# Turning fp16 halves of the attention probabilities by a DMA crossbar transpose in place of TensorE, in both attention stages of a two-layer transformer

## Chip, cores and metric

One core of a Trainium2 chip runs the whole program. The metric is the device time of one execution in microseconds (us), lower is better. The kernel before takes 863.03 us (median of 3 runs, 861.01 to 864.79).

## What is computed

The reference sends x (4 batches of 256 rows, width 256) through two layers. Layer 0 is a 16-head cross attention on 64 context rows and a quantised feed-forward. Layer 1 is an attention over 64 context rows and the 256 rows themselves, and a block with a second attention and a mixture of 4 experts. The two attentions of layer 1 are what the change touches:

```python
# _L1_xattn_ref: 16 heads of 128, 4 key/value heads, keys = 64 context rows, then 256 rows, causal
scores = jnp.einsum('blhd,bmhd->bhlm', q, k_full) * scale + mask
probs = jax.nn.softmax(scores, axis=-1)
out = jnp.einsum('bhlm,bmhd->blhd', probs, v_full)
return out.reshape(B, L, NUM_HEADS * HEAD_DIM) @ wo
# _L1_ffn_ref, its _attention: 16 heads of 128, causal, 256 rows
probs = jax.nn.softmax(scores.astype(jnp.float32), axis=-1).astype(q.dtype)
out = jnp.einsum('bhqk,bhkd->bhqd', probs, v)
```

## The kernel before

The program is five blocks, one after the other with a barrier between them (`PARTS`). Two of them matter here: the **context attention** (`layer1_ctx_attention`, about 110 to 455 us of the span) and the **self attention** (`layer1_attention`, about 480 to 787 us). Each works through 64 **slots**: n counts 16 groups (batch by group of four heads), j the four heads in a group, and k = 4n + j is the slot's number. Every engine has its own program, in which `slots(n, first, last)` writes out four slots in a fixed order; the order of the work is that written order, and engines are tied by counting semaphores only (`s[...]`; `done(eng, sem, count)` is a wait that is left out where the count is not positive). The fp32 operands of every matmul are held as an fp16 high half and an fp16 low half (value minus high half), and multiplied in three passes (`PASSES`).

For the probabilities of slot k, the before kernel does the following, with P = 128:

- `score` (TensorE, L855 and L1407) fills a PSUM bank with 128x512 scores (context: 192 columns for the first 128 rows, 320 for the second) or 128x384 (self: 128 and 256).
- `row_max` (VectorE), `exponent` (ScalarE, L991 and L1503) write unnormalised probabilities to `prob` in fp32 and their sums to `row_sum`; `row_inv` (VectorE) takes the reciprocal.
- The normalisation is shared: `prob_norm` (ScalarE, L999 and L1511) scales the first row block, the second instruction of `row_inv` (VectorE, L1142 and L1619) the other, in place.
- `prob_turn` (TensorE, L870 and L1420) turns four (context) or three (self) fp32 blocks of 128x128 into PSUM.
- `prob_hi` (ScalarE, L1006 and L1518) copies them from PSUM to `probT` as high halves, `prob_lo` (VectorE, L1149 and L1626) subtracts to get the low halves.
- `attend` (TensorE, L882 and L1432) multiplies the values with `probT`: 12 matmuls in the context attention, 6 in the self attention. `out_hi` (ScalarE, L1022 and L1525) and `out_lo` (VectorE, L1155 and L1632) split its result, and `out_project` (TensorE) takes it one slot later.

TensorE's slot k of the self attention is: turn probabilities k, score k+1, `turn` of queries and keys k+2, `out_project` k-1, `attend` k, and `project` k+4 (24 matmuls). In the context attention it is: score k+1, turn probabilities k, then parts of the next group's keys and values in the first three slots, `q_turn`, `out_project`, `q_project`, `attend` k.

Beside this, the two stages prepare weights of later blocks. SP (the queue that issues DMAs) loads the fp32 pieces of the next group (four of 128 KB in the context attention, two of 64 KB in the self attention) as soon as all pieces of the group before are split; ScalarE (`piece_hi`, L1016, at the very end of its slot, behind `out_hi` and `q_squares` L975, and in a group's first slot behind `group_out` L1028 too) and GpSimd (`split_piece`, L1264 to L1267, semaphore `wlo`) split one piece in each slot of the context attention. In the self attention GpSimd alone splits two pieces, in the first two slots of a group.

## Time and profile before

| | before |
|---|---|
| median of 3 runs | 863.03 us (861.01 to 864.79) |
| profiled execution | 863.91 us, its span 861.9 us |
| busy share PE / DVE / ACT / POOL | 83% / 84% / 64% / 62% |
| mean granted TensorE clock | 0.958 |
| DMA traffic | 23.55 MB, 27 GB/s over the span |

The span is what the profile covers of one execution; about 2 us lie around it. PE is TensorE's matmuls, PEld its weight loads, DVE VectorE, ACT ScalarE, POOL GpSimd, SPq the queue of SP. Shares are means over stages with different limits, so they are read stage by stage below.

### The profile page before, as it was taken

The numbers are of one execution on the slowest core, as the hardware profiler recorded it, in microseconds if no ns is written. First come the engines' busy times: TensorE is split into PE (matmuls) and PEld (weight loads), VectorE is DVE, ScalarE is ACT, GpSimd is POOL, SyncE is SP. The second block draws the span as 40 slices with busy tenths as digits, with TensorE's granted clock in tenths as the row PEclk, the third lists the DMA queues.
The fourth block names the chain that finished last, engine by engine and source line by source line (L and its number), as shares of the span: only waits on it lengthen the run. The fifth ranks groups of instructions, "written<-read, shape, count | busy, mean of one in ns | idle before, by whom it ended". The sixth has DMA issues, their size and how long they took to land. (4 is left out here: it accounts for less than half of the span.)

```text
span 861.9 us, 26122 instructions
## 1 busy us (share of the span) xinstructions
PE 717.2 (83%) x7472; PEld 597.1 (69%) x7472; DVE 721.6 (84%) x1855; ACT 551.0 (64%) x1683; POOL 534.5 (62%) x662
## 2 busy tenths in 40 slices
PE   2243379999999999999974799999999999994777
PEld 1032267777777777777753688888888888883455
DVE  5987678888888888888877899999999999996587
ACT  4551258887778877788863466666666666673623
POOL 4641156777776766677753877777777777774232
PEclk9997699999999999999997999999999999996789
DMA  8300100000000000000004000000000000000000
GB/s 295 97 1 13 32 2 26 25 24 24 24 24 24 24 24 24 24 24 24 24 25 111 2 14 7 6 6 6 6 6 12 6 6 6 6 7 25 1 22 29
DMA packets 32270, 23.55 MB, mean 27 GB/s; under 512 B 6768, under 2 KB 30448, under 8 KB 31728
## 3 DMA queue, kind: packets, MB, share of 16 engines
q1 hardware_dynamic: 32240, 23.17, 9.2%
q8 instruction: 16, 0.26, 0.1%
q14 instruction: 14, 0.11, 0.0%
HBM read 22.11 MB, written 1.05 MB: 27 GB/s over the span
## 5 line engine op out<-in xcount | busy, mean ns | idle before, releaser
L1377 PE MATMUL ps<-w_fqkv,hT 128*128 (+1 forms) x768 | 141.9, 277 | 5.5 <-DVE vpair L1583 4.0
L1380 PE MATMUL ps<-w_fqkv,hT 128*128 (+1 forms) x768 | 136.7, 222 | 0.0
L1711 POOL TENSOR_TENSOR rope_a<-qk_raw,tab_cos 128x512 f32<-128x512 f32 x64 | 81.6, 1276 | 44.5 <-DVE qk_raw L1576 42.6
L1718 POOL TENSOR_TENSOR rope_a<-rope_a,rope_b 128x512 f32<-128x512 f32 x64 | 81.5, 1273 | 34.8 <-DVE rope_b L1593 34.8
L1377 PEld LDWEIGHTS ps<-w_fqkv,hT 128*128 (+1 forms) x768 | 76.0, 99 | 17.2 <-DVE vpair L1583 3.6
L991 ACT ACTIVATE prob<-ps,exp_bias,small 128x192 f32<-128x192 f32 (+1 forms) x128 | 71.2, 560 | 18.9 <-DVE exp_bias L1132 16.9
L1241 POOL TENSOR_TENSOR rope_b<-rope_b 128x256 f32<-128x256 f32 x64 | 46.7, 729 | 50.7 <-DVE rope_b L1116 50.7
L1380 PEld LDWEIGHTS ps<-w_fqkv,hT 128*128 (+1 forms) x768 | 76.1, 99 | 2.4 <-issue 0.2
L882 PE MATMUL ps<-probT,vpair 128*128 128x128 f16 (+1 forms) x768 | 64.1, 233 | 11.8 <-DVE probT L1149 10.3
L882 PEld LDWEIGHTS ps<-probT,vpair 128*128 (+1 forms) x768 | 52.8, 98 | 20.4 <-DVE probT L1149 18.0
L1503 ACT ACTIVATE prob<-ps,neg_max 128x128 f32<-128x128 f32 (+1 forms) x128 | 52.8, 417 | 16.5 <-DVE neg_max L1608 15.5
L855 PE MATMUL ps<-kT,qkT 128*128 (+2 forms) x576 | 63.2, 238 | 0.0
L1495 ACT ACTIVATE qkT<-ps 128x512 f16<-128x512 f32 x64 | 38.2, 597 | 38.9 <-PE ps L1393 38.9
L1593 DVE TENSOR_TENSOR rope_b<-qk_raw,tab_sin 128x512 f32<-128x512 f32 x64 | 60.5, 945 | 0.0
L1576 DVE SCALAR_TENSOR_TENSOR qk_raw<-w_xkv,ps 128x512 f32<-128x512 f32 x64 | 43.7, 683 | 18.3 <-PE ps L1380 16.0
L895 PE MATMUL ps<-w_xo,oT 128*128 (+1 forms) x384 | 53.4, 274 | 1.9 <-DVE oT L1155 0.9
L824 PE MATMUL ps<-w_xq_moe,hT 128*128 (+1 forms) x768 | 54.5, 220 | 0.0
L1446 PE MATMUL ps<-w_fo,oT 128*128 (+1 forms) x384 | 53.0, 275 | 1.1 <-DVE oT L1632 1.1
L1128 DVE TENSOR_REDUCE neg_max<-ps 128x1 f32<-128x192 f32 (+1 forms) x128 | 47.8, 415 | 1.8 <-PE ps L855 0.4
L824 PEld LDWEIGHTS ps<-w_xq_moe,hT 128*128 (+1 forms) x768 | 48.2, 98 | 1.4
L1229 POOL TENSOR_TENSOR small<-small,neg_half 128x2 f32<-128x2 f32 x64 | 45.3, 708 | 5.0
L212 PE MATMUL ps<-const,xn 128*128 128x128 f32 x72 | 16.9, 425 | 37.7 <-DVE xn L203 21.5
(225 smaller groups left out, 2267.6 us busy)
## 6 DMA issues: line engine op xcount, KB each, us to landing
w_fo<-in_L_xattn_wq SPq DMA_DIRECT2D x2, 1024.0 KB, 10.5
w_fo<-in_L_xattn_wo SPq DMA_DIRECT2D x2, 1024.0 KB, 5.6
piece<-in_L_ffn_wq SPq DMA_DIRECT2D x16, 128.0 KB, 2.2
piece<-in_L_ffn_wk SPq DMA_DIRECT2D x16, 128.0 KB, 2.2
piece<-in_L_ffn_wv SPq DMA_DIRECT2D x16, 128.0 KB, 2.3
piece<-in_L_ffn_wo SPq DMA_DIRECT2D x16, 128.0 KB, 2.3
piece<-in_L_ffn_we SPq DMA_DIRECT2D x32, 64.0 KB, 1.8
x<-in_x SPq DMA_DIRECT2D x1, 1024.0 KB, 5.8
```

The costliest lines, as they stand in the source:

```text
L824: last = nc.tensor.matmul(q_rows[j % 2][:, P * t:P * t + P], hT[:, a, c, bass.ds(b * S + t * P, P)], m.w_xq[:, w, c, bass.ds(h * HD, HD)], ...
L855: last = nc.tensor.matmul(bank(2, at, at + width), m.qkT[:, j % 2, a, P * t:P * t + P], m.kT[:, n % 2, w, k0:k0 + width], start=False, sto ...
L882: last = nc.tensor.matmul(ps_o[:, o0:o0 + w_], m.vpair[:, n % 2, a, t], m.probT[:, j % 2, w, p0:p0 + w_], start=(t == 2 and i == 0), stop= ...
L895: last = nc.tensor.matmul(bank(5, 256 * t, 256 * t + 256), m.oT[:, j % 2, a, P * t:P * t + P], m.w_xo[:, w, h], start=(j == 0 and i == 0 a ...
L991: nc.scalar.activation(m.prob[:, j % 2, a0:a1], bank(2, a0, a1), ACT.Exp, bias=m.exp_bias[:, j % 2, t:t + 1], scale=rq[:, j, t:t + 1], acc ...
L1377: nc.tensor.matmul(bank(j % 2, 256 * t, 256 * t + 256), rows, m.w_fqkv[:, w, c, 0:2, bass.ds(h * HD, HD)], start=(c == 0 and i == 0), stop ...
L1380: last = nc.tensor.matmul(bank(2, P * t, P * t + P), rows, m.w_fqkv[:, w, c, 2, bass.ds(h * HD, HD)], start=(c == 0 and i == 0), stop=(c = ...
L1446: last = nc.tensor.matmul(bank(6, 256 * t, 256 * t + 256), m.oT[:, j % 2, a, P * t:P * t + P], m.w_fo[:, w, h], start=(j == 0 and i == 0 a ...
L1503: nc.scalar.activation(m.prob[:, j % 2, a0:a1], bank(4, a0, a1), ACT.Exp, bias=m.neg_max[:, j % 2, t:t + 1], accum_out=m.row_sum[:, j % 2, ...
L1593: nc.vector.tensor_tensor(by_half(m.rope_b[:, j % 2]), by_half(qk_raw[j % 2])[:, :, ::-1, :], m.tab_sin[:].rearrange("p t k (a d) -> p (t ...
L1711: nc.gpsimd.tensor_tensor(m.rope_a[:, j % 2], qk_raw[j % 2], m.tab_cos[:].rearrange("p t k d -> p t (k d)"), ALU.mult).then_inc(s["ra"], 1)
L1718: nc.gpsimd.tensor_tensor(m.rope_a[:, j % 2], m.rope_a[:, j % 2], m.rope_b[:, j % 2], ALU.add).then_inc(s["rope"], 1)
```

## The change

In both attention stages:

- `prob_norm` and the scaling in `row_inv` are gone. `prob_hi` now scales `prob` by `inv_sum` and writes the high halves of both row blocks, not turned, into a new buffer `prob_pair` (two ScalarE instructions in place of two); `prob_lo` computes scale times `prob` minus the high half into the same buffer's second part (two VectorE instructions in place of two).
- `prob_turn` is gone from TensorE. SP gets `turn_prob`: it waits for both low halves of slot k, and for `attend` of slot k-2, and issues one `dma_start_transpose` that writes the turned halves to `probT`, 128x1024 fp16 elements (256 KB) in the context attention and 128x768 (192 KB) in the self attention. `attend` waits for its landing (`turned`).
- `prob_lo` of slot k+1 now stands behind `out_lo` of slot k on VectorE.
- SP's loads are woven between the transposes. In the context attention one piece is loaded behind each transpose, and ahead of it SP waits until that slot's piece is split (`wlo`); each piece has a semaphore of its own. In the self attention the two loads stand behind the third transpose of a group.

```diff
+            def turn_prob(n, j):
+                k = 4 * n + j
+                sp.wait_ge(s["plo"], 2 * k + 2)
+                sp.sem_inc(s["pT"], 1)
+                done(sp, s["o"], k - 1)
+                sp.sem_inc(s["pT"], 1)
+                sp.dma_start_transpose(m.probT[:, j % 2], m.prob_pair[:, j % 2]).then_inc(s["turned"], 16)
+
+            def slots(n, last):
+                for j in range(4):
+                    turn_prob(n, j)
+                    if not last:
+                        sp.wait_ge(s["wlo"], 4 * n + j + 1)
+                        sp.sem_inc(s["piece_free"], 1)
+                        load(n + 1, j)
...
             def attend(n, j):
                 k = 4 * n + j
-                pe.wait_ge(s["plo"], k + 1)
-                pe.wait_ge(s["phi"], k + 1)
+                pe.wait_ge(s["turned"], 16 * (k + 1))
...
-            def prob_norm(n, j):
+            def prob_hi(n, j):
 
                 k = 4 * n + j
                 act.wait_ge(s["inv"], k + 1)
-                nc.scalar.activation(m.prob[:, j % 2, 0:192], m.prob[:, j % 2, 0:192], ACT.Copy,
-                                     scale=m.inv_sum[:, j % 2, 0:1]).then_inc(s["norm0"], 1)
-
-            def prob_hi(n, j):
-                k = 4 * n + j
-                act.wait_ge(s["pT"], k + 1)
-                done(act, s["o"], k - 1)
-                nc.scalar.activation(m.probT[:, j % 2, 0], ps_pT, ACT.Copy).then_inc(s["phi"], 1)
+                done(act, s["turned"], 16 * (k - 1))
+                for t, (a0, a1) in enumerate(((0, 192), (192, 512))):
+                    nc.scalar.activation(m.prob_pair[:, j % 2, a0:a1], m.prob[:, j % 2, a0:a1], ACT.Copy,
+                                         scale=m.inv_sum[:, j % 2, t:t + 1]).then_inc(s["phi"], 1)
...
             def prob_lo(n, j):
                 k = 4 * n + j
-                dve.wait_ge(s["phi"], k + 1)
-                nc.vector.tensor_tensor(m.probT[:, j % 2, 1], ps_pT, m.probT[:, j % 2, 0],
-                                        ALU.subtract).then_inc(s["plo"], 1)
+                for t, (a0, a1) in enumerate(((0, 192), (192, 512))):
+                    dve.wait_ge(s["phi"], 2 * k + t + 1)
+                    nc.vector.scalar_tensor_tensor(out=m.prob_pair[:, j % 2, 512 + a0:512 + a1], in0=m.prob[:, j % 2, a0:a1],
+                                                   scalar=m.inv_sum[:, j % 2, t:t + 1],
+                                                   in1=m.prob_pair[:, j % 2, a0:a1], op0=ALU.mult,
+                                                   op1=ALU.subtract).then_inc(s["plo"], 1)
...
                     out_lo(n, j)
+                    if not (last and j == 3):
+                        prob_lo(n + (j + 1) // 4, (j + 1) % 4)
```

The self attention's edits have the same form, with 128 and 256 columns, `probT[:, j % 2, 0:6]` as the destination and this order on SP:

```diff
+                for j in range(4):
+                    turn_prob(n, j)
+                    if j == 2 and not last:
+                        sp.wait_ge(s["wlo"], 2 * n + 2)
+                        sp.sem_inc(s["piece_free"], 1)
+                        load(n + 1)
```

**SP in the context attention's loop.** Before, the body of the loop is the four loads of a group, behind one wait:

```order
L779 DMA piece<-in_L_ffn_wq 128x2x128
L779 DMA piece<-in_L_ffn_wk 128x2x128
L779 DMA piece<-in_L_ffn_wv 128x2x128
L781 ISA
L781 DMA piece<-in_L_ffn_wo 128x256
```

Now, of the first two slots of the body:

```order
L789 DMA_TRANSPOSE probT<-prob_pair 128x8x128
L795 REGISTER_ALU
L778 ISA
L778 DMA piece<-in_L_ffn_wq 128x2x128
L785 ISA
L789 DMA_TRANSPOSE probT<-prob_pair 128x8x128
L795 REGISTER_ALU
L778 DMA piece<-in_L_ffn_wk 128x2x128
```

Each load now stands between two transposes (the `ISA` rows ahead of it, L778 with its wait on `wlo`, belong to it), so a transpose can't be issued before the load ahead of it has been.

**VectorE in the self attention's loop**, one slot. Before:

```order
L1626 TENSOR_TENSOR probT<-ps,probT 128x384
L77 ISA
L1608 TENSOR_REDUCE neg_max<-ps 128x1 x2
L1600 TENSOR_TENSOR qkT<-ps,qkT 128x512
L1593 TENSOR_TENSOR rope_b<-qk_raw,tab_sin 128x512
L1613 REGISTER_ALU
L1616 RECIPROCAL inv_sum<-row_sum 128x2
L1619 TENSOR_SCALAR prob,norm_sum<-prob,inv_sum 128x256
L1632 ISA
L1632 SCALAR_TENSOR_TENSOR oT<-ps,fcols,oT 128x256
```

Now (L1604 is `row_max`, L1596 the low halves of queries and keys, L1589 the rope, L1612 the reciprocal, L1627 `out_lo`, L1618 `prob_lo`):

```order
L1604 TENSOR_REDUCE neg_max<-ps 128x1 x2
L1596 TENSOR_TENSOR qkT<-ps,qkT 128x512
L1589 TENSOR_TENSOR rope_b<-qk_raw,tab_sin 128x512
L1609 REGISTER_ALU
L1612 RECIPROCAL inv_sum<-row_sum 128x2
L1627 ISA
L1627 SCALAR_TENSOR_TENSOR oT<-ps,fcols,oT 128x256
L1617 REGISTER_ALU
L1618 SCALAR_TENSOR_TENSOR prob_pair<-prob,inv_sum,prob_pair 128x128
L1618 SCALAR_TENSOR_TENSOR prob_pair<-prob,inv_sum,prob_pair 128x256
```

The subtraction for slot k that stood ahead of `row_max` is gone, and two instructions for slot k+1 stand behind `out_lo` of slot k, the one that reads `attend` of slot k.

## Rows read from the trace of the kernel before

**Rows 1.** the page: busy us and share of the span, instructions

```profile
PE 717.2 (83%) x7472; PEld 597.1 (69%) x7472; DVE 721.6 (84%) x1855; ACT 551.0 (64%) x1683; POOL 534.5 (62%) x662
```

**Rows 2.** windows: us, busy us (instructions) by engine, granted clock, DMA share, GB/s

```profile
80.00:90.00 10.00, 3.73 (x16) 2.08 (x16) 8.32 (x17) 0.00 (x0) 0.37 (x1) 0.62 0.00 0
...
200.00:300.00 100.00, 95.44 (x1082) 79.28 (x1080) 84.16 (x252) 80.15 (x301) 70.17 (x114) 1.00 0.10 26
600.00:700.00 100.00, 99.90 (x1075) 88.17 (x1073) 92.83 (x232) 68.54 (x196) 74.67 (x80) 1.00 0.02 7
```

**Rows 3.** line views of L1149 and L1626: ns min/median/max, first to last start

```profile
L1149 DVE TENSOR_TENSOR probT<-ps,probT x64: 676/678/693, 120.4 to 448.7; 128x512 f16<-128x512 f32 x64
...
L1626 DVE TENSOR_TENSOR probT<-ps,probT x64: 546/548/558, 485.1 to 783.4; 128x384 f16<-128x384 f32 x64
```

**Rows 4.** timeline of VectorE, context attention: start us, us (one prob_lo each slot)

```profile
288.26 0.68 DVE L1149 TENSOR_TENSOR probT<-ps,probT 128x512 f16<-128x512 f32 x1
...
295.35 0.68 DVE L1149 TENSOR_TENSOR probT<-ps,probT 128x512 f16<-128x512 f32 x1
...
309.36 0.68 DVE L1149 TENSOR_TENSOR probT<-ps,probT 128x512 f16<-128x512 f32 x1
```

**Rows 5.** timeline, first slot of a group of the context attention: start us, us

```profile
312.19 1.00 PE L882 MATMUL ps<-probT,vpair 128*128 128x256 f16 x12
...
313.23 0.38 ACT L1022 ACTIVATE oT<-ps 128x256 f16<-128x256 f32 x1 [0.28 <-PE ps L882]
...
313.54 0.28 ACT L975 ACTIVATE xn<-ps 128x128 f32<-128x128 f32 x1
...
313.65 0.42 DVE L1155 TENSOR_TENSOR oT<-ps,oT 128x256 f16<-128x256 f32 x1 [0.59 <-ACT oT L1022]
...
314.05 0.60 ACT L1028 ACTIVATE qk_raw<-ps 128x512 f32<-128x512 f32 x1
...
314.53 0.42 ACT L1016 ACTIVATE w_fqkv<-piece 128x256 f32 x1
...
315.83 0.67 POOL L1267 TENSOR_TENSOR w_fqkv<-xn,w_fqkv 128x256 f32 x1 [0.22 <-POOL xn L1264]
```

**Rows 6.** timeline of one attend of the self attention

```profile
691.76 0.66 PE L1432 MATMUL ps<-probT,vpair 128*128 128x256 f16 x6
```

**Rows 7.** line view with shapes kept apart: xcount | busy us, mean ns | idle before

```profile
L1626 DVE TENSOR_TENSOR probT<-ps,probT 128x384 f16<-128x384 f32 x64 | 35.1, 549 | 2.6 <-ACT probT L1518 2.6
...
L870 PEld LDWEIGHTS ps<-const,prob 128*128 128x128 f32 x256 | 30.9, 141 | 5.6 <-ACT prob L999 3.1
...
L1632 DVE SCALAR_TENSOR_TENSOR oT<-ps,fcols,oT 128x256 f16<-128x256 f32 x64 | 30.8, 481 | 1.7 <-ACT oT L1525 1.7
L1619 DVE TENSOR_SCALAR_CACHE_REDUCE prob<-prob,inv_sum 128x256 f32<-128x256 f32 x64 | 30.7, 480 | 2.3
L1525 ACT ACTIVATE oT<-ps,fcols 128x256 f16<-128x256 f32 x64 | 30.2, 472 | 1.8 <-PE ps L1432 1.8
...
L1511 ACT ACTIVATE prob<-prob,inv_sum 128x128 f32<-128x128 f32 x64 | 25.7, 402 | 18.3 <-DVE inv_sum L1616 16.8
...
L1420 PEld LDWEIGHTS ps<-const,prob 128*128 128x128 f32 x192 | 19.9, 141 | 12.1 <-ACT prob L1511 11.8
```

**Rows 8.** timeline of SP: start us, us that issuing one load takes

```profile
310.93 0.42 SPq L779 DMA_DIRECT2D piece<-in_L_ffn_wk  x1
```

**Rows 9.** DMA issues: xcount, KB each, median us from issue to landing

```profile
piece<-in_L_ffn_wq SPq DMA_DIRECT2D x16, 128.0 KB, 2.2
...
piece<-in_L_ffn_we SPq DMA_DIRECT2D x32, 64.0 KB, 1.8
...
w_fqkv<-in_L_ffn_weight SPq DMA_DIRECT2D x1, 256.0 KB, 2.9
```

**Rows 10.** DMA view of the window 600:700

```profile
DMA packets 1440, 0.66 MB, mean 7 GB/s; under 512 B 160, under 2 KB 1440, under 8 KB 1440
...
q1 hardware_dynamic: 1440, 0.66, 2.3%
```

More of the change, by code:

```diff
@@ L760, in layer1_ctx_attention @@
     s_nw, s_tab, s_pre = sem("x1_nw"), sem("x1_tab"), sem("x1_pre")
-    K = ("q", "sq", "rq0", "rq", "ra", "rb", "rope", "qT", "qhi", "qlo", "score", "max", "bias", "exp", "inv", "norm0", "norm1",
-         "pT", "phi", "plo", "o", "ohi", "olo", "wo", "wo_out", "x",
+    K = ("q", "sq", "rq0", "rq", "ra", "rb", "rope", "qT", "qhi", "qlo", "score", "max", "bias", "exp", "inv", "phi", "plo", "pT", "turned", "piece_free", "o", "ohi", "olo", "wo", "wo_out", "x",
          "k", "v", "ksq", "rk0", "rk", "ka", "kb", "krope", "vhi", "vlo", "kT", "khi", "klo",
-         "load", "wfull", "whi", "wlo")
+         "wfull", "whi", "wlo")
     s = {k: sem("x1_" + k) for k in K}
+    s_load = [sem(f"x1_load{i}") for i in range(4)]
     N = B * G
@@ L775, in _, with load @@
                 sp.dma_start(norm_w[:, i], m.io[k].partition_broadcast(P)).then_inc(s_nw, 16)
-            def load(n):
-                for i, k in enumerate(("wq", "wk", "wv")):
-                    sp.dma_start(m.piece[:, i].rearrange("p (c d) -> p c d", c=C),
-                                 wf[k][:, :, bass.ds(n * HD, HD)]).then_inc(s["load"], 16)
-                sp.dma_start(m.piece[:, 3], wf_o[:, n]).then_inc(s["load"], 16)
-            load(0)
-            with sp.Fori(1, N) as n:
-                sp.wait_ge(s["wlo"], 4 * n)
-                load(n)
+            def load(n, j):
+                if j < 3:
+                    sp.dma_start(m.piece[:, j].rearrange("p (c d) -> p c d", c=C),
+                                 wf[("wq", "wk", "wv")[j]][:, :, bass.ds(n * HD, HD)]).then_inc(s_load[j], 16)
+                else:
+                    sp.dma_start(m.piece[:, 3], wf_o[:, n]).then_inc(s_load[3], 16)
+            def turn_prob(n, j):
[13 more added lines that the diff above has]
+            for j in range(4):
+                load(0, j)
+            slots(0, False)
+            with sp.Fori(1, N - 1) as n:
+                slots(n, False)
+            slots(N - 1, True)
         @block.tensor
@@ L1031, in slots @@
                 for j in range(4):
-                    prob_hi(n, j)
                     if j != 0 and not (last and j >= 2):
@@ L1064, in _ @@
             exponent(0, 0)
-            prob_norm(0, 0)
+            prob_hi(0, 0)
             q_squares(0, 3)
@@ L1206, in _ @@
             row_inv(0, 0)
+            prob_lo(0, 0)
             slots(0, True, False)
@@ L1349, in load, with turn_prob, slots @@
                     sp.dma_start(m.piece[:, i, 0:P], w[:, n // 2, bass.ds((n % 2) * P, P)]).then_inc(s["load"], 16)
+            def turn_prob(n, j):
+                k = 4 * n + j
+                sp.wait_ge(s["plo"], 2 * k + 2)
+                sp.sem_inc(s["pT"], 1)
+                done(sp, s["o"], k - 1)
+                sp.sem_inc(s["pT"], 1)
+                sp.dma_start_transpose(m.probT[:, j % 2, 0:6], m.prob_pair[:, j % 2, 0:768]).then_inc(s["turned"], 16)
+            def slots(n, last):
+                for j in range(4):
+                    turn_prob(n, j)
[3 more added lines that the diff above has]
+                        load(n + 1)
             load(0)
-            with sp.Fori(1, N) as n:
-                sp.wait_ge(s["wlo"], 2 * n)
-                load(n)
+            slots(0, False)
+            with sp.Fori(1, N - 1) as n:
+                slots(n, False)
+            slots(N - 1, True)
             with nc.allow_non_contiguous_dma(reason="feature vectors, one number per partition"):
@@ L1410, in score @@
                 last.then_inc(s["score"], 1)
-            def prob_turn(n, j):
-                k = 4 * n + j
-                pe.wait_ge(s["norm0"], k + 1)
-                pe.wait_ge(s["norm1"], k + 1)
-                done(pe, s["phi"], k)
-                done(pe, s["plo"], k)
-                for at in (0, 128, 256):
-                    last = nc.tensor.transpose(bank(5, at, at + P), m.prob[:, j % 2, at:at + P], m.ident)
-                last.then_inc(s["pT"], 1)
             def attend(n, j):
                 k = 4 * n + j
-                pe.wait_ge(s["plo"], k + 1)
-                pe.wait_ge(s["phi"], k + 1)
+                pe.wait_ge(s["turned"], 16 * (k + 1))
                 done(pe, s["ohi"], k)
@@ L1453, in slots @@
                 for j in range(4):
-                    prob_turn(n, j)
                     if not (last and j == 3):
@@ L1557, in _ @@
             exponent(0, 0)
-            prob_norm(0, 0)
+            prob_hi(0, 0)
             slots(0, True, False)
@@ L1651, in slots @@
                     out_lo(n, j)
+                    if not (last and j == 3):
+                        prob_lo(n + (j + 1) // 4, (j + 1) % 4)
             def inner_stream(first):
@@ L1695, in _ @@
             row_inv(0, 0)
+            prob_lo(0, 0)
             slots(0, True, False)
```

87 lines of the change are left out of this document (32 added, 55 removed).

## The prediction

> **What bounds the kernel now.** I read the page's busy shares first [rows 1]: TensorE 83%, VectorE 84%, nobody full. That is a mean over stages, so the windows come next [rows 2]. From 600 to 700 us (self attention) TensorE is busy 99.9 of 100 us and VectorE 92.8; from 200 to 300 us (context attention) 95.4 and 84.2. Both stages are bound by throughput: TensorE has no gap that a late operand makes. The granted clock is 1.00 in both. DMA engines are busy 2% and 10%.
>
> The slot lengths come from the start of `prob_lo`, once per slot, 64 times per stage [rows 3]: 448.7 - 120.4 = 328.3 us for 63 steps of the context attention (mean 5.21), 783.4 - 485.1 = 298.3 us for 63 of the self attention (4.735). Within a group of the context attention the slots differ [rows 4]: four take 309.36 - 288.26 = 21.10 us, the first 295.35 - 288.26 = 7.09, since TensorE makes keys and values there, which leaves 14.0 for the other three.
>
> **What the change takes off.** TensorE loses three fp32 turns in a self slot and four in a context slot, at 141 ns of weight load each [rows 7]: 0.42 and 0.56 us. VectorE in the self attention loses 0.48 (scaling) and 0.55 (subtraction) and gains a 128x256 instruction at the 0.48 of L1632 and a 128x128 one, which I estimate at 0.35 to 0.40 [rows 7]: about 0.2 saved. ScalarE has two instructions for two. If nothing waited, the self slot could fall to about 4.4 (4.735 less 0.42 gives 4.3, VectorE's 93% of 4.735 less 0.2 gives 4.2, and some gaps stay): 63 x 0.335 = 21 us. The context attention could gain up to 63 x 0.56 = 35 us.
>
> **What it puts on the path.** Before, `prob_turn`, `prob_hi` and `prob_lo` of slot k+1 needed nothing of `attend` k. Now `prob_lo` k+1 stands behind `out_lo` k on VectorE, SP turns only after it, and `attend` k+1 waits for the landing. So attend k, its split, the subtraction, the transpose and attend k+1 form a loop: a slot can't be shorter than the loop. Write L for the time from issue to landing. Hops between engines count 0.05 each (1.04 from attend's start to `out_hi`'s, with 1.00 of attend [rows 5]).
>
> Self attention: attend 0.66 [rows 6]; `out_hi` 0.47, of which 0.37 until the next ScalarE instruction can start (rows follow each other with 0.1 overlap, 313.23 + 0.38 against 313.54 [rows 5]); `prob_hi` of 128 columns 0.40, 0.30 of it effective, and of 256 columns 0.47 as L1525; second `prob_lo` 0.48 as L1632 [rows 7]; four hops 0.2. Sum 2.48, say **2.5 + L**. The scores, maxima and exponents of the next slot don't lengthen this: they are ahead of attend k in the program of TensorE and done while it waits. The two loads stand behind the third transpose, and their issue (0.42 each [rows 8]) ends long before the fourth is wanted: nothing.
>
> Context attention, by values: 1.04, `out_hi` to `out_lo` 313.65 - 313.23 = 0.42, `out_lo` 0.34 effective [rows 5], two `prob_lo` 0.3 and 0.55, hops 0.15: 2.8 + L. But SP also waits for `wlo` and issues a load between two transposes, and that path is longer: 1.04, `out_hi` 0.31, `q_squares` 314.05 - 313.54 = 0.51, `piece_hi` 0.42, GpSimd's subtraction 0.67 [rows 5], load issue 0.42 [rows 8] plus 0.03, hops 0.15: **3.55 + L**. The first slot of a group has `group_out` ahead of `piece_hi`, 0.60 more [rows 5]. A group is 4 x 3.55 + 0.6 + 4 L = 14.8 + 4 L.
>
> **L is the unknown**; no row shows a transpose, or an SBUF to SBUF transfer. Ordinary loads land in 1.8 us (64 KB), 2.2 (128 KB) and 2.9 (256 KB) [rows 9]. From below, a transpose that costs as a copy of its bytes takes 2.9 for 256 KB and, between the rows, 2.5 for 192 KB. A turned block of 128 fp16 has rows of 256 B, so I also count packets: 1440 packets took 2.3% of 16 engines in 100 us, 36.8 / 1440 = 0.026 us each [rows 10]. The 64 KB load has 128 rows, 8 per DMA engine, 0.2 us, so 1.6 is fixed. 1024 packets of 256 B are 64 per engine: 1.6 + 64 x 0.026 = 3.2; 768 give 2.8. From above I double a packet's price, since a packet must be scattered over 128 partitions: 4.9 and 4.1. I take the middle between counted and doubled, nearer to the packet rows than to the byte rows because of the small pieces: L = 4.0 and 3.4.
>
> The Trainium skill, "Advanced Engine Details and Errata", X-Bar Transpose (TRN2), says that transposes by DMA run as fast as ordinary ones; by it L would be 2.9 and 2.5, which is the second case below. No run here shows it yet.
>
> **The sum.** Context attention: 15.75 groups x (14.8 + 16.0) = 485 us for 328: +157. Self attention: 63 x 5.9 = 372 for 298: +73. In each stage the first `attend` also waits for a whole L in place of turn, copy and subtraction, 2 us more: +4. Sum +234. The profiled execution took 863.91 us, so 1098; the median of the runs is 0.9 lower, and I forecast **1097 us**. With the doubled packet it is +213 + 117 + 6: about 1200. The case's own range is 1030 to 1200.
>
> **Rivals.**
> 1. *A copy's price.* L = 2.9 and 2.5: 15.75 x 26.4 = 416, +88; 63 x 5.0 = 315, +17; fills +3: 971 us. For it: the time grows by bytes between 64 and 256 KB [rows 9], and no HBM is involved. Against: the loads' packets are two to four times longer.
> 2. *Slow crossbar.* A packet costs three times the row, L = 6.6 and 5.3: 15.75 x 41.2 = 649, +321; 63 x 7.8 = 491, +193; fills +9: 1386 us.
> 3. *TensorE's clock falls.* It would now wait some 3 us in each context slot. From 80 to 90 us it was busy 3.7 of 10 us and was granted 0.62, between its levels of 1.2 and 2.4 GHz [rows 2]. At the lower level `attend`, which is on the loop, would double: 63 x (1.0 + 0.66) = +105, 1202 us. Against: it would still be busy over half of the time.
> 4. *The other side, the landing is hidden.* If a transpose between two SBUF buffers lands in 1.0, the loop is shorter than the engines' work in the self attention (3.5 against 4.4, -21 us), and in the context attention three slots take 4.55, the first keeps its 7.09: 20.7 x 15.75 = 326, -2. Time 841 us. It decides at L = 1.5 or so: there three context slots take 5.05, 7.09 + 15.15 = 22.2, 350 us, +22, which the 21 of the self attention pay back, and the time does not change. For it: all rows read HBM. Against: 1.6 us is fixed in the smallest piece load [rows 9, 10].
>
> The Trainium skill, "VectorE: DVE Perf Modes", The three transpose paths, has 1309 ns for one 128x128 block through the DMA crossbar and 390 ns on TensorE, and its rules for kernel authors advise TensorE where PSUM will do as the destination. One block at that price would already stand near the break-even of rival 4, and eight blocks go in one transfer here. The trace of before agrees that TensorE's turn is cheap in the pipeline (141 ns of weight load each [rows 7]).
>
> **Chances.** Forecast 0.50; copy's price 0.20; slow crossbar 0.13; clock 0.07; no change 0.03; landing hidden 0.07. A measurement of this kernel can tell 0.5% from no change, 4 us. Faster 0.07, same 0.03, slower 0.90. The range leaves out rival 4, the no-change case and the slow tail: 955 to 1290 us.
>
> **What would show it.** In the profile of the changed kernel: L1149's and L1626's successors once per 7.7 us in the context and 5.9 us in the self attention; TensorE's busy share in both windows at 55 to 75%, with its idle time ahead of `attend` and ended by the DMA; transposes at 4.0 and 3.4 us to landing; SP in the context attention released by GpSimd's `wlo` last, in the self attention by VectorE's `prob_lo`; granted clock near 1.00 there; other stages as long as before. I am wrong if TensorE stays above 95% busy in the self attention (rival 4), if slots lengthen though L is short (another wait), or if the loop without L isn't 3.55 and 2.5.

## The result, and the profile after

The changed kernel takes 1100.2 us (median of 4 runs, 1098.6 to 1100.8) against 862.6 us of the kernel before on the same chip: 1.275 times as long, with a 95% interval of 1.272 to 1.278. The profiled execution took 1100.22 us, its span 1098.0 us, the mean granted clock was 0.893. By profiled executions that is 1100.2 - 863.9 = +236.3 us.

The page, busy us and shares, to be read beside [rows 1]:

```profile
PE 717.5 (65%) x7024; PEld 582.9 (53%) x7024; DVE 696.6 (63%) x1727; ACT 546.3 (50%) x1683; POOL 546.0 (50%) x662
```

GpSimd is busy 12 us longer than before, TensorE as long (with 448 matmuls fewer), VectorE 25 us shorter. So nearly all of the 236 us are waiting. The windows of context and self attention, columns as in [rows 2]:

```profile
200.00:300.00 100.00, 65.59 (x681) 53.04 (x680) 51.80 (x164) 54.66 (x206) 47.32 (x78) 0.89 0.24 51
...
750.00:850.00 100.00, 75.52 (x816) 65.39 (x816) 76.56 (x171) 53.51 (x158) 63.38 (x66) 1.00 0.18 38
```

TensorE is down from 95.4 to 65.6 us of 100 in the context attention and from 99.9 to 75.5 in the self attention. The table of waits of TensorE, VectorE and GpSimd names the cause (us in total, times, longest):

```profile
DVE oT L1152 <- ACT oT L1022: 193.2, 64, 5.5
PE ps L886 <- DMA probT<-prob_pair: 131.2, 64, 4.5
...
PE ps L1434 <- DMA probT<-prob_pair: 98.1, 63, 5.9
```

L886 and L1434 are `attend`: once per slot TensorE runs dry until the transpose lands. The first row is `out_lo`, which waits for the same chain one step later.

For the length of a slot I take `out_lo` (L1152 and L1627), once per slot, and for the transposes their own line views (ns of the issue min/median/max, first to last start, and the time to landing):

```profile
L1152 DVE TENSOR_TENSOR oT<-ps,oT x64: 423/425/427, 126.5 to 610.1; 128x256 f16<-128x256 f32 x64
```

```profile
L1627 DVE SCALAR_TENSOR_TENSOR oT<-ps,fcols,oT x64: 458/484/485, 651.3 to 1023.5; 128x256 f16<-128x256 f32 x64
```

```profile
L789 SPq DMA_TRANSPOSE probT<-prob_pair x64: 1231/1241/2284, 121.0 to 604.8; - x64
...
DMA to landing us min/median/max: 3.0/3.1/4.7
```

```profile
L1354 SPq DMA_TRANSPOSE probT<-prob_pair x64: 1211/1212/1754, 646.8 to 1019.1; - x64
...
DMA to landing us min/median/max: 2.7/2.7/2.9
```

Context slots: 483.6 / 63 = 7.68 us. Self slots: 372.2 / 63 = 5.91 us. The same lines of before span 123.8 to 450.9 and 488.3 to 785.7, so the stages account for +156.5 and +74.8 us, and 5 us are left for their starts and ends. Both stage terms of the prediction (+157, +73) are met. L is not: 3.1 and 2.7 us, not 4.0 and 3.4. So the loop without L must be longer than predicted by nearly as much: 7.68 - 3.1 = 4.58 and 5.91 - 2.7 = 3.21.

Where it is longer, the timeline shows link by link. A slot of the context attention (start us, us), rows of the loop alone:

```profile
320.47 1.00 PE L886 MATMUL ps<-probT,vpair 128*128 128x256 f16 x12 [1.57 <-DMA probT<-prob_pair]
...
321.51 0.38 ACT L1022 ACTIVATE oT<-ps 128x256 f16<-128x256 f32 x1 [1.06 <-PE ps L886]
...
321.81 0.28 ACT L980 ACTIVATE xn<-ps 128x128 f32<-128x128 f32 x1
...
322.33 0.41 ACT L1016 ACTIVATE w_fqkv<-piece 128x256 f32 x1
...
323.01 0.67 POOL L1265 TENSOR_TENSOR w_fqkv<-xn,w_fqkv 128x256 f32 x1 [0.87 <-ACT w_fqkv L1016]
...
323.85 0.38 SPq L778 DMA_DIRECT2D piece<-in_L_ffn_wk  x1
...
324.52 1.24 SPq L789 DMA_TRANSPOSE probT<-prob_pair  x1
...
327.63 1.78 PE L886 MATMUL ps<-probT,vpair 128*128 128x256 f16 x12 [2.10 <-DMA probT<-prob_pair]
```

The links are the predicted ones: `attend`, `out_hi`, `q_squares`, `piece_hi`, GpSimd's subtraction, the load, the transpose. From start to start they take 1.04, 0.30, 0.52, 0.68, 0.84, 0.67 and 3.11. The first three are as predicted. The next three (`piece_hi`, GpSimd, the load) hold 0.26, 0.17 and 0.25 us more than the 0.42, 0.67 and 0.42 that the prediction priced for their work, and it had 0.18 for all three of these hops: +0.5. The last row shows the other part: this `attend` took 1.78 us, not 1.00. Its window (columns as in [rows 2]):

```profile
327.60:329.50 1.90, 1.87 (x16) 1.69 (x17) 0.00 (x0) 0.27 (x2) 1.50 (x3) 0.50 0.00 0
```

The granted clock was 0.50, the lower of TensorE's two levels (1.2 GHz, the other is 2.4), after TensorE had stood for 2.10 us. Twelve of the 64 attends took 1.78 us, all at this clock. Over the stage (130 to 610 us, granted clock 0.86) they were busy 75.2 / 63 = 1.19 us each, in the kernel before (127 to 450 us, clock 1.00) 62.7 / 63 = 0.99: +0.2 a slot, or 13 us.

The same in the self attention, with the rope and GpSimd's row ahead of it:

```profile
708.55 1.26 POOL L1723 TENSOR_TENSOR h<-h,xn 128x512 f32 x1
...
708.69 1.67 DVE L1589 TENSOR_TENSOR rope_b<-qk_raw,tab_sin 128x512 f32<-128x512 f32 x1
...
709.59 0.67 PE L1434 MATMUL ps<-probT,vpair 128*128 128x256 f16 x6 [1.60 <-DMA probT<-prob_pair]
...
710.39 0.47 ACT L1522 ACTIVATE oT<-ps,fcols 128x256 f16<-128x256 f32 x1 [1.20 <-PE ps L1434]
...
711.03 0.48 DVE L1627 SCALAR_TENSOR_TENSOR oT<-ps,fcols,oT 128x256 f16<-128x256 f32 x1 [0.59 <-ACT oT L1522]
...
711.43 0.89 DVE L1618 SCALAR_TENSOR_TENSOR prob_pair<-prob,inv_sum,prob_pair 128x128 f16<-128x128 f32 x2
...
712.48 1.24 SPq L1354 DMA_TRANSPOSE probT<-prob_pair  x1
...
715.27 0.67 PE L1434 MATMUL ps<-probT,vpair 128*128 128x256 f16 x6 [1.34 <-DMA probT<-prob_pair]
```

0.80, 0.64, 0.40, 1.05 and 2.79, 5.68 in all. The path runs over VectorE, `out_lo` and then both `prob_lo` in series, not over ScalarE's two `prob_hi` and the last `prob_lo`; in the whole stage `prob_lo` waits 0.5 us for `prob_hi` (the first row by shape below). The rope took 1.67 us beside a GpSimd instruction, where its neighbour a slot later takes 0.68; both of its sources lie in SBUF. `prob_lo` now has two SBUF sources as well, and by shape (xcount | busy us, mean ns):

```profile
L1618 DVE SCALAR_TENSOR_TENSOR prob_pair<-prob,inv_sum,prob_pair 128x128 f16<-128x128 f32 x64 | 42.7, 668 | 0.6 <-ACT prob_pair L1514 0.5
...
L1618 DVE SCALAR_TENSOR_TENSOR prob_pair<-prob,inv_sum,prob_pair 128x256 f16<-128x256 f32 x64 | 31.6, 494 | 0.0
```

The smaller one is the slower: its fastest takes 340 ns, its mean 668. That was nowhere in the prediction, and became the main finding of the later experiments.

### The profile page after: what moved, and what is told of

It is laid out like the page before. It is cut to its first block and busy times, and to the rows that moved or that the text cites. A ratio compares the mean times of both kernels' runs of the same rounds, so it can differ in the third digit from the quotient of the medians.

```text
span 1098.0 us, 25740 instructions
## 1 busy us (share of the span) xinstructions
PE 717.5 (65%) x7024; PEld 582.9 (53%) x7024; DVE 696.6 (63%) x1727; ACT 546.3 (50%) x1683; POOL 546.0 (50%) x662
## 3 DMA queue, kind: packets, MB, share of 16 engines
HBM read 22.11 MB, written 1.05 MB: 21 GB/s over the span
## 5 line engine op out<-in xcount | busy, mean ns | idle before, releaser
L886 PE MATMUL ps<-probT,vpair 128*128 128x128 f16 (+1 forms) x768 | 76.6, 256 | 131.2 <-DMA probT<-prob_pair 131.2
L1152 DVE TENSOR_TENSOR oT<-ps,oT 128x256 f16<-128x256 f32 x64 | 27.2, 425 | 193.2 <-ACT oT L1022 193.2
L886 PEld LDWEIGHTS ps<-probT,vpair 128*128 (+1 forms) x768 | 59.2, 107 | 148.7 <-DMA probT<-prob_pair 119.9
L1434 PE MATMUL ps<-probT,vpair 128*128 128x256 f16 (+1 forms) x384 | 44.7, 255 | 98.1 <-DMA probT<-prob_pair 98.1
L1434 PEld LDWEIGHTS ps<-probT,vpair 128*128 128x128 f16 x384 | 30.6, 100 | 118.8 <-DMA probT<-prob_pair 116.0
L1627 DVE SCALAR_TENSOR_TENSOR oT<-ps,fcols,oT 128x256 f16<-128x256 f32 x64 | 31.0, 484 | 83.0 <-ACT oT L1522 83.0
L873 PE MATMUL ps<-kT,qkT 128*128 (+2 forms) x576 | 76.4, 278 | 0.0
L1022 ACT ACTIVATE oT<-ps 128x256 f16<-128x256 f32 x64 | 24.5, 383 | 99.8 <-PE ps L886 99.8
L1618 DVE SCALAR_TENSOR_TENSOR prob_pair<-prob,inv_sum,prob_pair 128x128 f16<-128x128 f32 (+1 forms) x128 | 69.4, 581 | 0.6 <-ACT prob_pair L1514 0.5
L1006 ACT ACTIVATE prob_pair<-prob,inv_sum 128x192 f16<-128x192 f32 (+1 forms) x128 | 57.8, 499 | 23.3 <-DVE inv_sum L1138 23.3
L1522 ACT ACTIVATE oT<-ps,fcols 128x256 f16<-128x256 f32 x64 | 30.3, 473 | 73.6 <-PE ps L1434 73.6
L1265 POOL TENSOR_TENSOR w_fqkv<-xn,w_fqkv 128x256 f32 (+1 forms) x48 | 33.1, 689 | 65.9 <-ACT w_fqkv L1016 65.8
```

The lines of the kernel that those rows point to most:

```text
L873: last = nc.tensor.matmul(bank(2, at, at + width), m.qkT[:, j % 2, a, P * t:P * t + P], m.kT[:, n % 2, w, k0:k0 + width], start=False, sto ...
L886: last = nc.tensor.matmul(ps_o[:, o0:o0 + w_], m.vpair[:, n % 2, a, t], m.probT[:, j % 2, 4 * w + p0:4 * w + p1:2] if t == 2 else m.probT[ ...
L1006: nc.scalar.activation(m.prob_pair[:, j % 2, a0:a1], m.prob[:, j % 2, a0:a1], ACT.Copy, scale=m.inv_sum[:, j % 2, t:t + 1]).then_inc(s["ph ...
L1434: last = nc.tensor.matmul(bank(7, o0, o0 + w_), vbuf[j][:, a, t], m.probT[:, j % 2, 3 * w + p0:3 * w + p1], start=first, stop=(t == 1 and ...
L1618: nc.vector.scalar_tensor_tensor(out=m.prob_pair[:, j % 2, 384 + a0:384 + a1], in0=m.prob[:, j % 2, a0:a1], scalar=m.inv_sum[:, j % 2, t:t ...
```

## The experiments

**Theory.** The time is the loop over attend, split, subtraction, transpose and landing; it can be shortened link by link, or broken by attending later. **Rivals:** the transposes load the memory or the clock falls, whatever the order is; or an engine, VectorE above all, would bind right behind the loop. All ratios are to the kernel before, times are medians. Slot lengths are `out_lo`'s first to last start over 63.

### 1. SP's order (sp_behind)

Context attention alone: SP issues transpose k+1 first, then waits for `wlo` of slot k and loads.

```diff
                 for j in range(4):
                     turn_prob(n, j)
-                    if not last:
-                        sp.wait_ge(s["wlo"], 4 * n + j + 1)
-                        sp.sem_inc(s["piece_free"], 1)
-                        load(n + 1, j)
+                    if j > 0:
+                        if not last:
+                            reload(n, j - 1)
+                    elif not first:
+                        reload(n - 1, 3)
```

> Context attention only: SP issues the transpose of slot k+1 first and does its wait for the split piece and the load of slot k behind it. If SP's wait for the piece sets the loop there (attend, split, squares, piece_hi, GpSimd's subtraction, load issue, transpose), the loop falls back to the path by values: 1.26 + 0.41 + 0.34 + 0.87 + 0.16 + 3.1 + 0.1 = 6.2 us a slot instead of 7.68, and the program to about 1010 us. By the sums of the prediction alone (3.55 against 2.8) it would save 0.75 a slot, 47 us, 1053. If the path by values is the one that ends last already, nothing changes: 1100. The self attention stays at 5.9 a slot in all cases.

Measured: 1038.0 us, ratio 1.201 [1.198, 1.204]. Context slots 421.5 / 63 = 6.69, self slots 5.91 as in the changed kernel. The waits of SP, first of the changed kernel, then of this one:

```profile
SPq L796 <- POOL w_fqkv L1265: 249.3, 45, 7.3
SPq L796 <- POOL w_fo L1265: 76.8, 15, 5.8
```

```profile
SPq L786 <- DVE prob_pair L1150: 308.0, 64, 28.0
```

SP had been released by GpSimd's split 60 times; now it is by `prob_lo` each time. Two waits that lie in one queue without having to do with each other cost 1.0 us a slot, 62 us. It is the path that the prediction put first, and its length over the value path (predicted 0.75 a slot, 0.9 with `group_out`) is about right. The 1053 us by the sums of the prediction was the nearer forecast; the value path re-measured from the changed kernel, 6.2 us and 1010 us in all, was too short, as its slots take 6.69.

### 2. The order on VectorE (lo_first, lo_first_sp)

`prob_lo` of slot k+1 ahead of `out_lo` of slot k (in the self attention `prob_hi` ahead of `out_hi` too), so that the transpose no longer needs attend k. Two transposes can then be under way, so `turned` becomes two semaphores, by parity of j.

```diff
-                    out_lo(n, j)
                     if not (last and j == 3):
                         prob_lo(n + (j + 1) // 4, (j + 1) % 4)
+                    out_lo(n, j)
```

> Both stages: the halves of slot k+1 are made ahead of the split of slot k's output on VectorE (and on ScalarE in the self attention), with two completion semaphores by slot parity so that two transposes may be in flight. If the loop attend, out_lo, prob_lo, transpose, attend is the cause of the self attention's 5.9 us slots, they fall to 4.5 to 5.0 us (then scores to attend, 7.4 us over two slots, or the engines bound them): 57 to 90 us less. The context attention keeps its 7.7 us, since SP still waits for the piece behind attend. Sum 1010 to 1045 us. Rival: if it is the load on the DMA or engine time that makes the slot, nothing falls: 1100.

> Both edits together. Loop theory: in the context attention neither values nor SP tie the transpose of slot k+1 to attend of slot k any more, so its slots fall to what the engines need, 4.7 to 5.3 us, and the self attention's to 4.5 to 5.0. Sum 845 to 920 us. Rival (the latency is paid per slot whatever the order, or transposes disturb each other when two are in flight): stays above 1000 us.

Measured: alone 1085.0 us, ratio 1.255 [1.251, 1.259], slots 7.62 and 5.69. With SP's order of experiment 1 as well 981.0 us, ratio 1.134 [1.131, 1.136], slots 375.9 / 63 = 5.97 and 5.73. By itself the edit gives 15 us, on top of SP's order 57 us: in the context attention SP's path hid it (7.68 to 7.62, against 6.69 to 5.97). Both expectations missed: slots of 4.5 to 5.0 us were wanted in the self attention, and 1010 to 1045 and 845 to 920 us in all. The rival of the second, over 1000 us, isn't met either. In the self attention of the second TensorE still waits for the landing:

```profile
PE ps L1442 <- DMA probT<-prob_pair: 69.8, 59, 5.9
```

The transpose is issued in the same slot as its attend, and what TensorE does in between is shorter than the path through the landing.

### 3. The crossbar against a copy (plain_copy)

The transposes are replaced with ordinary DMAs of the same bytes between the same buffers. Left out is the turning.

```diff
-                sp.dma_start_transpose(m.probT[:, j % 2], m.prob_pair[:, j % 2]).then_inc(s["turned"], 16)
+                sp.dma_start(m.probT[:, j % 2], m.prob_pair[:, j % 2].rearrange("p (b q) -> p b q", b=8)).then_inc(s["turned"], 16)
```

> The transpose is replaced by an ordinary DMA of the same bytes from prob_pair to probT in both stages, which leaves out the turning of the probabilities; all waits and the order stay. If a transpose costs what a copy of its bytes costs, landing stays at 3.1 and 2.7 us, slots at 7.7 and 5.9, and the time at 1100 us. If the small rows and the turning are what makes it long, landing falls to about 2.2 us, slots by 0.9 and 0.5 us, and the time to about 1012 us.

Measured: 1044.0 us, ratio 1.208 [1.204, 1.211]; slots 446.0 / 63 = 7.08 and 353.9 / 63 = 5.62. The page's DMA issues (xcount, KB each, us to landing):

```profile
probT<-prob_pair SPq DMA_DIRECT2D x64, 256.0 KB, 2.3
probT<-prob_pair SPq DMA_DIRECT2D x64, 192.0 KB, 2.1
```

The crossbar costs 0.8 and 0.6 us of landing (3.1 and 2.7 against 2.3 and 2.1), and 56 us of the 236. The slots give back 0.60 and 0.29 us of it, and the 1012 us expected missed; where the rest went was not traced. 180 us of the loss stay with a plain copy, so most of it isn't the crossbar's: it is having a DMA, its landing and SP's order in the loop at all. The packets of the changed kernel, from 200 to 300 us, with 13 transposes in it:

```profile
DMA packets 16880, 5.11 MB, mean 51 GB/s; under 512 B 13936, under 2 KB 16880, under 8 KB 16880
```

The trace has 13,312 packets of 256 B among them, 1024 for each transpose as the prediction counted, at 21 ns in the mean: 64 on each of 16 engines make 1.4 us of the 3.1. In plain_copy a 256 KB copy is 128 packets of 2 KB at 85 ns, 8 on each engine, 0.7 us. The difference is about the 0.8 us of landing. The Trainium skill, "Advanced Engine Details and Errata", X-Bar Transpose (TRN2), has transposes as fast as ordinary DMAs; these landings at 256 and 192 KB disagree with it by a third.

### 4. Each transpose in two (halves_apart)

On top of sp_behind the high halves are turned by a transpose of their own as soon as ScalarE has written them, the low halves by a second one.

```diff
-                sp.wait_ge(s["plo"], 2 * k + 2)
+                sp.wait_ge(s["phi"], 2 * k + 2)
...
-                sp.dma_start_transpose(m.probT[:, j % 2], m.prob_pair[:, j % 2]).then_inc(s["turned"], 16)
+                sp.dma_start_transpose(m.probT[:, j % 2, 0:4], m.prob_pair[:, j % 2, 0:512]).then_inc(s_turned[0][j % 2], 16)
+                sp.wait_ge(s["plo"], 2 * k + 2)
...
+                sp.dma_start_transpose(m.probT[:, j % 2, 4:8], m.prob_pair[:, j % 2, 512:1024]).then_inc(s_turned[1][j % 2], 16)
```

> sp_behind (1038 us) with each transpose cut in two: the high halves are turned as soon as ScalarE has written them, the low halves (128 KB and 96 KB) behind prob_lo; only the second lies on the loop. If landing goes by size (3.1 us at 256 KB, 2.7 at 192 KB, so 0.4 for 64 KB), the second lands in 2.3 and 2.1 us and the slots lose 0.8 and 0.6 less some waiting for SP's issue (1.2 us each): 960 to 990 us. If the time is fixed per transfer, or SP's issue of the first delays the second, nothing is won: 1030 us or more.

Measured: 1025.0 us, ratio 1.188 [1.185, 1.191]; context slots 405.6 / 63 = 6.44 (6.69 without the cut), self slots 376.8 / 63 = 5.98 (5.91). A line view of the second transpose in the context attention:

```profile
L793 SPq DMA_TRANSPOSE probT<-prob_pair x64: 1188/1189/2042, 121.1 to 526.7; - x64
...
DMA to landing us min/median/max: 2.4/2.4/3.4
```

Half of the bytes land in 2.4 us where all take 3.1, so 1.7 of the 3.1 doesn't go by bytes (3.1 - 2 x 0.7), and the issue takes 1.19 us against 1.24. A cut saves 0.7 and costs a second issue of 1.2 us on SP. The 960 to 990 us expected missed: 0.25 of the 0.8 us arrive in a context slot, and a self slot gets 0.07 longer.

### 5. Attend one slot later (late_attend, before_late)

late_attend: `prob_lo` k in slot k, `attend`, `out_hi`, `out_lo` k in slot k+1, `out_project` k in slot k+2; SP's loads behind the transposes, parity semaphores, eight value buffers in the self attention in place of four. before_late: the kernel before, TensorE turning, with the same shift of `attend` and what follows it, and the eight value buffers too. TensorE's order in both:

```diff
-                    if not (first and j == 0):
-                        out_project(n - (j == 0), (j - 1) % 4)
-                    attend(n, j)
+                    if not (first and j < 2):
+                        out_project(n - (j < 2), (j - 2) % 4)
+                    if not (first and j == 0):
+                        attend(n - (j == 0), (j - 1) % 4)
```

> Transposes stay, and attend of slot k moves one slot later on TensorE (out_hi, out_lo, out_project and the group's output with it); prob_lo of slot k stands in slot k behind row_max (context) or v_lo (self), where it stood before the change; two completion semaphores by parity, SP's loads behind the next transpose, and eight value buffers in place of four in the self attention. A landing now has about a slot's time. If only latency in the loop made the change slow, slots fall to the engines' work: self 4.4 to 4.7 us, context 4.7 to 5.2, and the time to 815 to 865 us. If the transposes or the added VectorE work cost something of their own (disturbed VectorE instructions, DMA engines, SP), slots stay above 5.3 us in both stages and the time above 900 us.

> Control: the kernel before with TensorE's turns, and attend one slot later in the same way as in late_attend. The self attention is bound by TensorE at 99.9% busy, so its 4.735 us slots stay; the context attention may win up to the 5% that TensorE is idle, 15 us. 848 to 866 us. If it reaches late_attend's time, the gain there is the order's and not the transposes'.

Measured: late_attend 972.1 us, ratio 1.127 [1.125, 1.129], slots 375.7 / 63 = 5.96 and 346.9 / 63 = 5.51. before_late 882.2 us, ratio 1.023 [1.020, 1.025], slots 342.6 / 63 = 5.44 and 290.0 / 63 = 4.60. Both forecasts missed: late_attend is past the 900 us and 5.3 us that its text gave to a cost of the transposes or of VectorE beside the latency, and before_late shows that the shift by itself shortens a self slot by 0.12 us (297.4 / 63 = 4.72 to 4.60) and lengthens a context slot by 0.25 (327.1 / 63 = 5.19 to 5.44).

TensorE's wait for the DMA is no longer among the long ones in late_attend's table of waits, and yet the slots are far from 4.4. Its self attention, windows, then `prob_lo` by shape, then the timeline of VectorE and GpSimd at two places:

```profile
600.00:700.00 100.00, 81.99 (x847) 68.03 (x847) 90.19 (x178) 53.13 (x164) 63.47 (x66) 1.00 0.20 42
```

```profile
L1638 DVE SCALAR_TENSOR_TENSOR prob_pair<-prob,inv_sum,prob_pair 128x128 f16<-128x128 f32 x64 | 72.6, 1134 | 0.0
...
L1638 DVE SCALAR_TENSOR_TENSOR prob_pair<-prob,inv_sum,prob_pair 128x256 f16<-128x256 f32 x64 | 51.7, 808 | 0.0
```

```profile
703.53 1.27 POOL L1728 TENSOR_TENSOR rope_a<-qk_raw,tab_cos 128x512 f32<-128x512 f32 x1 [0.38 <-DVE qk_raw L1592]
703.66 1.88 DVE L1638 SCALAR_TENSOR_TENSOR prob_pair<-prob,inv_sum,prob_pair 128x128 f16<-128x128 f32 x2
...
705.47 0.61 DVE L1624 TENSOR_REDUCE neg_max<-ps 128x1 f32<-128x128 f32 x2
...
887.99 0.77 DVE L1638 SCALAR_TENSOR_TENSOR prob_pair<-prob,inv_sum,prob_pair 128x128 f16<-128x128 f32 x2
888.80 1.27 POOL L1743 TENSOR_TENSOR h<-h,xn 128x512 f32<-128x512 f32 x1 [3.54 <-ACT xn L1547]
```

VectorE is busy 90 of 100 us with fewer instructions than before (178 against 232 in [rows 2], 9.8 against 11.0 a slot). The pair of `prob_lo` takes 1.88 us, 1134 + 808 ns in the mean, where the prediction has 0.35 to 0.40 and 0.48. The reduction next to it, from PSUM, has its usual time. So behind the loop stands VectorE, and it is VectorE stretched, not VectorE with more work. The stretch goes with GpSimd: the 20 of the stage's 128 `prob_lo` that have no GpSimd instruction beside them took 341 ns (2 of 128 columns) and 470 to 486 ns (18 of 256), as in the last pair above, and the 108 that have one took 665 ns or more (128 columns) and 672 or more (256). What two SBUF sources have to do with it, the next experiment asks.

### 6. The exponents in PSUM (late_psum, prob_psum, late_psum_self)

`exponent` writes into a PSUM bank that the change left free (3 in the context attention, 5 in the self attention), and `prob_hi` and `prob_lo` read it there, so `prob_lo` has one SBUF source. The bank is there once, so `exponent` waits for the halves of the slot before, and `prob_lo` for both of `prob_hi`.

```diff
-                    nc.scalar.activation(m.prob[:, j % 2, a0:a1], bank(4, a0, a1), ACT.Exp,
+                    nc.scalar.activation(bank(5, a0, a1), bank(4, a0, a1), ACT.Exp,
...
-                                                   in0=m.prob[:, j % 2, a0:a1],
+                                                   in0=bank(5, a0, a1),
```

late_psum is late_attend with this in both stages (in the context attention `prob_lo` also moves ahead of `row_max`), prob_psum the changed kernel with this alone.

> late_attend with one more edit: the exponents are written into a PSUM bank that the change left free (in both stages), so that the halves are made from PSUM and prob_lo has one SBUF source. Theory: with attend late, VectorE bounds, and prob_lo is stretched only because both of its sources lie in SBUF beside GpSimd's work. Then prob_lo falls from 1134 and 808 ns to about 0.4 and 0.5 us in the self attention and from 749 and 582 to about 0.4 and 0.55 in the context attention, VectorE loses up to 1.0 us of 5.5 in a self slot, and the self slot falls to what TensorE can do, 4.4 to 4.8 us. The next exponents must now wait for both halves of the slot before, which may give part of it back. In the context attention the slot stays at 5.4 to 5.9. Total 890 to 950 us against 972 of late_attend. Rival: the stretch is not what bounds, since VectorE's order and its waits for ScalarE do: prob_lo gets short but the self slot stays at 5.3 to 5.5 and the total above 960. Second rival: prob_lo stays stretched from PSUM too; total 972 or more.

> The changed kernel with this one edit alone: exponents into the free PSUM bank, halves from there. Here prob_lo lies on the loop of attend, split, transpose and attend. Theory: prob_lo of 128 columns falls from 668 ns to about 0.4 us and each loop loses 0.1 to 0.3 us; in the self attention that is 5.9 to 5.7 us a slot, in the context attention, where SP's wait for GpSimd is the longer path, nothing. Both halves of prob_hi are now waited for ahead of the first prob_lo, which costs up to 0.2 of it. Total 1085 to 1102 us. Rival: the stretch is a large part of the loop, 0.5 us a slot in both stages: 1040 us.

Measured: late_psum 929.7 us, ratio 1.078 [1.076, 1.080], slots 391.8 / 63 = 6.22 and 291.2 / 63 = 4.62. prob_psum 1088.6 us, ratio 1.262 [1.260, 1.265], slots 486.5 / 63 = 7.72 and 359.5 / 63 = 5.71. Of late_psum, `prob_lo` by shape, one pair in the timeline, and the window:

```profile
L1640 DVE SCALAR_TENSOR_TENSOR prob_pair<-ps,inv_sum,prob_pair 128x256 f16<-128x256 f32 x64 | 30.5, 476 | 0.0
...
L1640 DVE SCALAR_TENSOR_TENSOR prob_pair<-ps,inv_sum,prob_pair 128x128 f16<-128x128 f32 x64 | 22.0, 343 | 0.5 <-ACT prob_pair L1534 0.3
```

```profile
703.81 1.27 POOL L1730 TENSOR_TENSOR rope_a<-qk_raw,tab_cos 128x512 f32<-128x512 f32 x1 [0.20 <-DVE qk_raw L1594]
703.98 0.73 DVE L1640 SCALAR_TENSOR_TENSOR prob_pair<-ps,inv_sum,prob_pair 128x128 f16<-128x128 f32 x2
```

```profile
600.00:700.00 100.00, 96.05 (x1031) 83.16 (x1029) 86.18 (x215) 66.24 (x199) 76.51 (x82) 1.00 0.23 48
```

The same operation on the same numbers: 1134 ns with both sources in SBUF, 343 with one in PSUM; 808 and 476. It is no longer stretched beside GpSimd: 124 of the 128 lie wholly within GpSimd's work, and none of them took more than 351 and 478 ns. So it takes both, two SBUF sources and GpSimd at work. The self slot loses 0.88 us, TensorE is back at 96 of 100. In the changed kernel, where VectorE is not the bound, the same edit gives 0.20 us a self slot and nothing in the context attention. The Trainium skill, "SBUF — State Buffer", Who interferes with whom, says that a VectorE instruction with two SBUF inputs contends with a GpSimd instruction that reads SBUF, and one with at most one SBUF input, outside VectorE's two-port modes, doesn't. These rows agree with it.

In the context attention I was wrong: 6.22 in place of the 5.4 to 5.9 that I gave it. The single bank, or `prob_lo` ahead of `row_max`, seems to cost more there than the stretch; the two weren't tried apart (ScalarE's `exponent` waits 88.5 us for `exp_bias`, 54.6 in late_attend). So a third kernel keeps `prob` in SBUF in the context attention:

> Both stages with transposes and attend one slot later, the exponents in PSUM in the self attention alone; the context attention as in late_attend, 375.7 us, where the PSUM version took 391.8. Theory: the stages add up: 929.7 less 16 gives 914 us (908 to 920). Rival: the context attention's 391.8 came from a lower granted clock or another cause that stays: 925 to 932 us.

Measured: 912.8 us (912.5 to 914.1), ratio 1.058 [1.056, 1.061], slots 375.3 / 63 = 5.96 and 288.5 / 63 = 4.58. The stages add up.

### 7. Is the transpose worth anything where it is hidden? (self_late_dma, self_late_pe)

The context attention is that of before in both. self_late_dma: the self attention of late_psum. self_late_pe: the self attention of before_late, TensorE turning.

> The context attention as before; the self attention with the transposes, attend one slot later and the exponents in PSUM, as in the run with both edits, where its slots took 4.62 us against 4.735 of before. Theory: the self attention repeats its 291 us for 298, and 2 to 4 us of fill and drain go back: 857 to 862 us, 0.995 to 1.0 of before. Rival 1: once the landing is hidden TensorE's saved turns (0.42 us a slot) show as well, slots at 4.4 us: 845 us or less. Rival 2: the stage's gain is eaten by its start and end: 863 to 868 us.

> The kernel before with one edit: attend one slot later in the self attention alone, the turning by TensorE kept. Theory: its slots take 4.60 us as when both stages had the edit, so most of what the self attention gains comes from attend standing later and not from the transposes: 290 us for 298, 855 to 860 us, the same within 0.4% as with transposes by DMA. Rival: the transposes are worth what they take off TensorE, and this kernel is over 0.5% slower than the one with transposes.

Measured: 860.4 us (12 runs, 857.4 to 864.6), ratio 0.998 [0.996, 1.000], and 860.2 us (12 runs), ratio 0.997 [0.9955, 0.998]. `out_lo` of the first, then of the second:

```profile
L1641 DVE SCALAR_TENSOR_TENSOR oT<-ps,fcols,oT x64: 464/484/485, 494.9 to 783.0; 128x256 f16<-128x256 f32 x64
```

```profile
L1639 DVE SCALAR_TENSOR_TENSOR oT<-ps,fcols,oT x64: 479/480/484, 495.0 to 783.5; 128x256 f16<-128x256 f32 x64
```

288.1 and 288.5 us, against 297.4 of before: 4.57 and 4.58 a slot. The 9 us come from attending later and not from the transposes. Some 6 us go back, since the first `out_lo` stands 43 us behind the last of the stage before, in place of 37. Freeing TensorE of three turns (0.42 us a slot) brings nothing that can be measured (0.998 and 0.997 of the kernel before); its busy time falls from 99.7 to 96.0 of 100 us and the slot stays. No version here beats the kernel before by 0.5%.

## Why the prediction was right, and where it was not

- **The sum.** 1097 us predicted, 1100 measured; stage terms +157 and +73 predicted, +156.5 and +74.8 measured; starts and ends +4 and 5. The form of the sum is right, a loop of attend, split, subtraction, transpose and landing that sets the slot. That the number comes out this close is luck: the next two points are misses of some 100 us each that cancel.
- **L** was the step with the widest bounds and is the term that was mis-sized: 4.0 and 3.4 us taken, 3.1 and 2.7 measured. The count of packets (3.2 and 2.8), which the prediction had as one end, comes within 0.1 us: the trace has 1024 packets of 256 B for 256 KB, at 21 ns where 26 were taken, on some 1.7 us fixed. What went wrong was to raise their price for the scattering. By itself the miss is 15.75 x 3.6 + 63 x 0.7 = 57 + 44 = 101 us.
- **The loop without L** was mis-sized the other way: 3.55 (3.70 with `group_out`'s share) and 2.5 predicted, 4.58 and 3.21 measured, +0.88 and +0.71, or 55 + 45 = 100 us. In the context attention about 0.5 of it are the hops over ScalarE to GpSimd to SP and from one DMA issue to the next, priced at 0.05 each from a hop from TensorE to ScalarE; 0.2 are the longer attends, the twelve at the lower clock above all; 0.2 are left unexplained. In the self attention the path ran over VectorE (0.64 + 0.40 + 0.89 in the timeline above, where the one over ScalarE was priced at 0.37 + 0.77 + 0.48 and a hop), 0.26 longer; the hops from TensorE to ScalarE, to SP and from the landing to TensorE hold another 0.24; and the stretch of `prob_lo` 0.20, by prob_psum. The prediction named this as one way to be wrong.
- **Which path is the longer one** was right in its form: SP's wait for `wlo` in the context attention. Taking it away gave 62 us.
- **VectorE saves 0.2 in a self slot** was wrong in the reason: its `prob_lo` of 128 columns, estimated at 0.35 to 0.40, took 0.67 in the changed kernel and 1.13 once VectorE bound. The estimate came from rows whose sources lie in PSUM or that have one source. Off the bound it cost little; in late_attend it is the bound.
- **Rivals.** A copy's price had L = 2.9 and 2.5; a copy between SBUF buffers in fact lands in 2.3 and 2.1, and a transpose between that rival and the forecast. The clock did fall in the context attention, to 0.86 in the mean where the prediction has near 1.00; but the attends took 1.19 us in the mean, 1.78 in twelve of 64, not double in all of them: 13 us, not 105. In the self attention, from 750 to 850 us, it stayed at 1.00. The landing was not hidden. Once it is hidden by order, the gain of 21 us that rival 4 gave the self attention isn't there either: of its 9 us none is due to the turns.

What stays open: why the context attention takes 5.96 us with attend late and DMA transposes, 5.44 with attend late and TensorE turning and 5.21 [rows 3] before, though no table shows a wait for the landing in the first; and what holds the self slot at 4.57 when TensorE has been relieved (TensorE's weight loads wait 25 us in late_psum for GpSimd's rope; that this holds the slot is argued only, not tried).

## What to carry to other kernels

A DMA in place of engine work on a path that a slot must close costs its whole landing, however little work it saves; look for the loop first, price every hop between queues (here 0.17 to 0.26 us to GpSimd, to SP and from one issue of SP to the next), and try the consumer a slot later before moving the work (it gave 9 us in the self attention here, and cost 15 in the context attention). Work out what each queue has in front of the new instruction: an unrelated wait on SP (62 us) cost more than the crossbar (56). And when an instruction's second source moves from PSUM to SBUF, ask what GpSimd does at that time.
